# Up projection of sequences three to eight: seven quarter products of 256 columns per pair of chunks in place of two full chunks of 512 columns

## The diff under test

From the third sequence on the up projection works on pairs of chunks. The pair's weights (256 hidden features x 512) and the normalised rows (512 x 512) are cut into quarters, and the product is formed from seven products of quarters or of sums of quarters in place of eight. Each product is four matmuls of 256 columns (two blocks of features, high and low part). The sums of rows are those that keys and values use already. The sums of weight quarters are formed by GpSimd once, in the second sequence, and stored in device memory. They come back as four groups per pair (three of 256 KB, one of 128 KB), each with one slot. Product 1, 6, 7 and 4 add up in region X, 5 and 3 in Y, and 2 stands in Z (banks 4, 5, 6). ScalarE copies X after products 1, 6 and 7 (a snapshot) and after 4, and VectorE adds snapshots to Y or Z. The ReLU then reads the joined sum from SBUF. The first pair runs between the products of keys and values.

```diff
+PRODUCT_GROUP = {1: (0, 0), 2: (0, 2), 5: (1, 0), 6: (1, 2), 4: (2, 0), 3: (2, 2), 7: (3, 0)}
+LAST_OF_GROUP = (2, 6, 3, 7)
+PAIRS = 8
+UP_ORDER = ([(1, 0), (2, 0), (5, 0), (6, 0), (7, 0), (4, 0), (3, 0), (1, 1), (2, 1), (5, 1)]
+            + [(p, j + (p in (1, 2, 5))) for j in range(1, PAIRS) for p in (6, 7, 4, 3, 1, 2, 5)
+               if j + (p in (1, 2, 5)) < PAIRS])
+UP_AT = {product: n + 1 for n, product in enumerate(UP_ORDER)}
+BANK_OF = (7, 4, 5, 6)
...
+            def keep_up_sums(j):
+                sp.wait_ge(up_sum_set, 4 * (j + 1))
+                for dst, src in ((up_store[j, 1], win_hi[:, T4, 1, :]),
+                                 (up_store[j, 2][:, 0:2 * P], win_lo[:, T4, 1, 0:2 * P]),
+                                 (up_store[j, 3][:, 0:2 * P], win_lo[:, T4, 1, 2 * P:])):
+                    sp.dma_start(dst, src.bitcast(F32)).then_inc(up_sum_kept, 16)
...
+            def up_group(j, g):
+                n = D if g < 3 else 2 * P
+                sp.dma_start(up_ring[:, g].rearrange("p k h -> p (k h)")[:, 0:n].bitcast(F32), up_store[j, g][:, 0:n]
+                             ).then_inc(up_in[g], 16)
+            def next_group(b, j, g):
+                sp.wait_ge(up_mm, up_done(b, LAST_OF_GROUP[g], j))
+                up_group((j + 1) % PAIRS, g)
...
+                nc.gpsimd.tensor_tensor(t1, b12, b11, ALU.subtract).then_inc(up_sum_set, 1)
+                nc.gpsimd.tensor_tensor(t3, b22, b12, ALU.subtract).then_inc(up_sum_set, 1)
+                pool.wait_ge(up_sum_set, 4 * j + 1)
+                nc.gpsimd.tensor_tensor(t2, b22, t1.bitcast(F32), ALU.subtract).then_inc(up_sum_set, 1)
+                pool.wait_ge(up_sum_set, 4 * j + 3)
+                nc.gpsimd.tensor_tensor(t4, b21, t2.bitcast(F32), ALU.subtract).then_inc(up_sum_set, 1)
...
...
+                for j in range(1, PAIRS):
+                    snapshot(b, j, 2)
+                    if j < 3:
+                        norms(b, j + 1, False)
+                    snapshot(b, j, 3)
+                    if j == 5 and not last:
+                        roots(b + 3, slice(0, R))
+                    even_high(b, j)
+                    hidden_hi(b, 2 * j)
+                    hidden_hi(b, 2 * j + 1)
+                    if j + 1 < PAIRS:
...
+            def join(b, j, c, rows, region, i):
+                nc.vector.scalar_tensor_tensor(out=rows(full[:, c % 2, :]), in0=region,
+                                               scalar=uscale_c[:, c:c + 1], in1=snap[:, i - 1, :], op0=ALU.mult,
+                                               op1=ALU.add).then_inc(joined, 1)
+            def join_11(b, j):
+                dve.wait_ge(snapped, snap_done(b, j, 1))
+                dve.wait_ge(up_mm, up_done(b, 2, j))
+                if j:
+                    dve.wait_ge(hid_set, b * H + (2 * j - 1))
+                else:
+                    dve.wait_ge(kv_biased, kv_done(b, D5B))
+                join(b, j, 2 * j, low_rows, Z, 1)
+            def join_22(b, j):
+                dve.wait_ge(snapped, snap_done(b, j, 3))
+                if j:
+                    dve.wait_ge(hid_set, b * H + 2 * j)
+                else:
+                    dve.wait_ge(kv_biased, kv_done(b, D6B))
+                join(b, j, 2 * j + 1, high_rows, Y, 3)
+            def join_12(b, j):
+                dve.wait_ge(up_mm, up_done(b, 3, j))
+                join(b, j, 2 * j + 1, low_rows, Y, 2)
+            def summed_lo(b, c):
+                dve.wait_ge(relu_set, b * H + (c + 1))
+                nc.vector.scalar_tensor_tensor(out=hid_lo[:, c % HID_SLOTS, :], in0=full[:, c % 2, :], scalar=0.0,
+                                               in1=hid_hi[:, c % HID_SLOTS, :].bitcast(F32), op0=ALU.max,
+                                               op1=ALU.subtract).then_inc(hid_set, 1)
...
+            def behind_join(base, b, j, last):
+                if j == 1:
+                    products(base, b, 2, 0)
+                if j == 2:
+                    products(base, b, 3, 1)
+                if j == 3:
+                    combine(base, b)
+                if j == 4 and not last:
+                    dve.wait_ge(x_rows_in, b * (16 * R) + 16 * R)
+                    step(row_stats(0, x_rows[0]))
+                    step(row_stats(1, x_rows[1]))
+                if j == 5:
+                    attention_scale(b)
+                    attention_bias(base)
+                    if not last:
+                        next_scales(base, b)
+                if j >= 6 and not last:
+                    normalise_cols(base, b, 2 * (j - 6), False)
+            def behind_split(base, b, j, last):
+                if j < 3:
+                    accumulate(base, b, j + 1)
+                if j == 3:
+                    residual(base, b, 0)
+                if j == 4 and not last:
+                    step(row_stats(2, x_rows[2]))
+                    step(row_stats(3, x_rows[3]))
+                    landed(base, count[0])
+                    moments(base, slice(0, R))
+                if j == 5:
+                    residual(base, b, 1)
+                if j >= 6 and not last:
+                    normalise_cols(base, b, 2 * (j - 6) + 1, False)
...
+                for j in range(PAIRS):
+                    if j:
+                        join_22(b, j)
+                        behind_join(base, b, j, last)
+                    join_12(b, j)
+                    summed_lo(b, 2 * j)
+                    summed_lo(b, 2 * j + 1)
+                    if j + 1 < PAIRS:
+                        join_11(b, j + 1)
+                    behind_split(base, b, j, last)
...
                 product(z, quarter(0, 1, 1), K_LOW, True)
+                pe.wait_ge(out_set, b * R)
+                up_product(b, 1, 0)
                 pe.wait_ge(kv_biased, kv_done(b, D6A))
                 product(x0, quarter(1, 1, 0), T4, False)
+                up_product(b, 2, 0)
                 pe.wait_ge(kv_biased, kv_done(b, D1B))
                 product(x1, summed_quarter(S2, 1), T2, False)
+                up_product(b, 5, 0)
                 pe.wait_ge(kv_biased, kv_done(b, D5A))
                 product(w, summed_quarter(S1, 1), T1, True)
+                up_product(b, 6, 0)
                 pe.wait_ge(kv_biased, kv_done(b, D4B))
                 product(x1, summed_quarter(S3, 1), T3, False)
+                up_product(b, 7, 0)
                 pe.wait_ge(kv_biased, kv_done(b, D3B))
                 product(w, summed_quarter(S4, 1), V_LOW, False)
                 pe.wait_ge(kv_biased, kv_done(b, D6B))
-                product(3, quarter(1, 1, 1), T4, False)
...
+            def up_product(b, p, j):
+                group, at = PRODUCT_GROUP[p]
+                if p in (1, 5, 7, 4):
+                    pe.wait_ge(up_in[group], b * 128 + (16 * j - 192))
+                if p == 1 and j:
+                    pe.wait_ge(copied, b * PAIRS + (j - 2 * PAIRS))
+                if p == 5 and j:
+                    pe.wait_ge(joined, joined_12(b, j - 1))
+                if p == 6:
+                    pe.wait_ge(snapped, snap_done(b, j, 1))
+                if p == 7:
+                    pe.wait_ge(snapped, snap_done(b, j, 2))
+                if p == 4:
+                    pe.wait_ge(snapped, snap_done(b, j, 3))
+                if p == 3:
+                    pe.wait_ge(joined, joined_22(b, j))
+                region = X if p in (1, 6, 7, 4) else Y if p in (5, 3) else Z
+                for k in range(2):
+                    sign = up_ring[:, group, at + k, :]
+                    if p in (1, 2, 4):
+                        rows = high_rows if p == 4 else low_rows
+                        n = k if p == 1 else 2 + k
+                        hi, lo = rows(zt_hi[:, n, :]), rows(zt_lo[:, n, :])
+                    else:
+                        s = {5: S1, 6: S2, 7: S3, 3: S4}[p]
+                        hi, lo = sz_hi[:, s, k, :], sz_lo[:, s, k, :]
+                    mm(region, sign, hi, start=(p in (1, 5, 2) and k == 0), stop=False, skip_group_check=True)
+                    last = mm(region, sign, lo, start=False, stop=(k == 1), skip_group_check=True)
+                last.then_inc(up_mm, 1)
+            def down_half(b, c, rows):
+                if rows[0] == 0:
+                    pe.wait_ge(hid_set, b * H + (c + 1))
+                    pe.wait_ge(down_in[c % RING], b * 64 + (16 * (c // RING + 1) - 128))
+                sign = down_ring[:, c % RING, :]
+                for r in rows:
+                    s = slice(r * P, (r + 1) * P)
+                    mm(banks[r][:], hid_hi[:, c % HID_SLOTS, s], sign, start=(c == 0), stop=False)
+                    last = mm(banks[r][:], hid_lo[:, c % HID_SLOTS, s], sign, start=False, stop=(c == H - 1))
+                if rows[-1] == R - 1:
+                    last.then_inc(down_mm, 1)
...
+            def sequence(b):
+                keys_values_7(b)
+                for j in range(1, PAIRS):
```

(148 more changed lines are left out.)

339 lines of the change are left out of this document (197 added, 142 removed).

## What the kernel has to compute

```python
x = X                                             # (8, 512, 512)
xn = layernorm(x)
up_w, down_w = sign(up_weight), sign(down_weight) # (2048, 512), (512, 2048)
hidden = relu(einsum('bsd,hd->bsh', xn, up_w) * up_scale)
ffn = einsum('bsh,dh->bsd', hidden, down_w) * down_scale * output_scale
QKV = layernorm(xn) @ W_in + b_in                 # K and V are rotated
A = 0.5 * sum_s(cos_sim(K) * cos_sim(V)) + 0.5    # one number for each feature
y = (A * Q) @ W_out + b_out + xn
return x + y + ffn
```

## Baseline

| | |
|---|---|
| median of 3 runs | 827.31 us (826.68 to 827.74) |
| the profiled execution | 827.21 us, span 825.4 us |
| granted TensorE clock | 1.00 |
| PE busy | 814.8 us (99%), 3610 matmuls |
| PEld busy (weight loads) | 671.2 us (81%) |
| DVE busy | 573.8 us (70%) |
| ACT busy | 320.4 us (39%) |
| POOL busy | 145.4 us (18%) |
| DMA | 114.78 MB, mean 139 GB/s |
| chain that ended last | PE 97%, DVE 1% |

### Its profile

One profiled execution on the slowest core, in us unless ns is written; L12 is line 12 of the kernel. 1 busy time (PEld: TensorE's weight loads), 2 busy tenths in 40 slices (PEclk: granted clock), 3 DMA queues, 4 the chain that ended last, 5 costly groups with the idle time before them and its releaser, 6 DMA issues.

```text
span 825.4 us, 11465 instructions
## 1 busy us (share of the span) xinstructions
PE 814.8 (99%) x3610; PEld 671.2 (81%) x3610; DVE 573.8 (70%) x1067; ACT 320.4 (39%) x601; POOL 145.4 (18%) x162
## 2 busy tenths in 40 slices
PE   6999999999999999999999999999999999999998
PEld 4788888888888888888888888888888888888886
DVE  7965776689685685956859568694786856776423
ACT  5575333543443333433424335143341432424332
POOL 3368003002030020400203002130021201121000
PEclk9999999999999999999999999999999999999999
DMA  8387617473136632265223651246512655114411
GB/s 283 103 278 247 215 57 288 123 220 104 52 116 198 170 105 98 97 189 172 80 102 117 188 173 56 102 140 191 167 49 89 183 172 166 51 64 130 146 32 52
DMA packets 62716, 114.78 MB, mean 139 GB/s; under 512 B 7904, under 2 KB 8032, under 8 KB 62688
## 3 DMA queue, kind: packets, MB, share of 16 engines
q1 hardware_dynamic: 62688, 114.43, 43.5%
HBM read 97.60 MB, written 16.81 MB: 139 GB/s over the span
## 4 chain that ended last, share of the span: by engine, by line
PE 97%; DVE 1%; ACT 0%; DMA 0%; SPq 0%; issue 0%
PE bank L1346 14%; PE bank L1360 14%; PE bank L1347 14%; PE bank L1361 14%; PE bank L1229 8%; PE bank L1228 8%; PE bank L1227 8%; PE bank L1284 5%; PE bank L1286 5%; PE bank L1285 5%; PE bank L1368 1%; PE bank L1241 0%; DMA res<-in_w_in 0%; DVE win_lo L897 0%; PE bank L1234 0%; ACT win_hi L621 0%
## 5 line engine op out<-in xcount | busy, mean ns | idle before, releaser
L1346 PE MATMUL bank<-zt_hi,up_ring 128*128 128x512 f32 x480 | 187.7, 391 | 0.0
L1347 PE MATMUL bank<-zt_lo,up_ring 128*128 128x512 f32 x480 | 186.9, 389 | 0.0
L1040 DVE TENSOR_TENSOR hid_lo<-full,hid_hi 128x512 fp32r<-128x512 f32 x128 | 95.1, 747 | 121.3 <-ACT hid_hi L712 120.8
L711 ACT ACTIVATE full<-bank,uscale_c 128x512 f32<-128x512 f32 x128 | 88.1, 689 | 231.4 <-PE bank L1347 231.1
L1360 PE MATMUL bank<-down_ring,hid_hi 128*128 128x512 f32 x416 | 161.9, 389 | 0.0
L1361 PE MATMUL bank<-down_ring,hid_lo 128*128 128x512 f32 x416 | 161.9, 389 | 0.0
L1347 PEld LDWEIGHTS bank<-zt_lo,up_ring 128*128 128x128 f32 x480 | 90.1, 188 | 18.6
L1346 PEld LDWEIGHTS bank<-zt_hi,up_ring 128*128 128x128 f32 x480 | 90.1, 188 | 18.5
L698 ACT ACTIVATE junk<-kvb 128x512 bf16<-128x512 f32 x64 | 40.4, 631 | 164.1 <-DVE kvb L920 134.7
L1360 PEld LDWEIGHTS bank<-down_ring,hid_hi 128*128 128x128 f32 x416 | 78.1, 188 | 17.1 <-DVE hid_lo L1040 0.9
L1361 PEld LDWEIGHTS bank<-down_ring,hid_lo 128*128 128x128 f32 x416 | 78.1, 188 | 16.1
(11 more groups left out here) (188 smaller groups left out, 1435.6 us busy)
## 6 DMA issues: line engine op xcount, KB each, us to landing
up_ring<-up_store SPq DMA_DIRECT2D x108, 256.0 KB, 2.6
down_ring<-down_store SPq DMA_DIRECT2D x96, 256.0 KB, 2.6
res<-in_x SPq DMA_DIRECT2D x8, 1024.0 KB, 5.2
out<-res SPq DMA_DIRECT2D x32, 256.0 KB, 2.0
xz<-in_x_cols SPq DMA_DIRECT2D x6, 1024.0 KB, 5.7
xz<-in_up SPq DMA_DIRECT2D x16, 256.0 KB, 3.9
xz<-in_down SPq DMA_DIRECT2D x14, 256.0 KB, 4.3
kvb<-in_x SPq DMA_DIRECT2D x14, 256.0 KB, 3.5
```

Of the source, the lines that this page charges most:

```text
L711: nc.scalar.activation(full[:, c % FULL_SLOTS, :], bank[:], ACT.Relu, scale=uscale_c[:, c:c + 1])
L1040: nc.vector.tensor_tensor(hid_lo[:, c % HID_SLOTS, :], full[:, c % FULL_SLOTS, :], hid_hi[:, c % HID_SLOTS, :].bitcast(F32), ALU.subtract) ...
L1346: mm(bank[:], sign[:, k, :], zt_hi[:, k, :], start=(k == 0), stop=False)
L1347: last = mm(bank[:], sign[:, k, :], zt_lo[:, k, :], start=False, stop=(k == K - 1))
```

## Expected

The prediction took TensorE to bound the kernel where the change acts. From 827.3 us it took off 12.7 for shorter matmuls and added 2 for waits, giving about 816.5 us, with a range of 807 to 830 us.

## Measured

Slower: a run takes 3.0% more time than it did.

The kernel after took 852.06 us (851.51 to 854.01) against 827.49 us for the kernel before. The ratio is 1.0304, with a 95% interval of 1.0291 to 1.0317. The forecast was 816.5 us, in a range of 807 to 830 us.

The account below looks back on a forecast made before the run.

Parts of the forecast that it names:

- TensorE as the bound, busy all the time: In one sequence of the loop, TensorE was read as busy for 106.00 of 106.00 us, so it bounds the kernel.
- The distance of the 256-column matmuls: In the up projection, matmul to matmul was taken as 120 ns, between 101 to 126 ns and a recorded load of 188.
- The saving of 0.26 us per pair: In the up projection, 28 matmuls of 256 columns take 3.36 us per pair against 3.62; 12.7 us less over 48 pairs.
- Copies and joins at about 0.45 us: Three joins and four copies per pair, about 0.45 us each; VectorE gains some 11 us per sequence, within 32 us idle.
- The 106 us that the forecast read as one sequence: The loop stretch of 106.00 us taken as one sequence, with VectorE busy for 73.79 us and ScalarE for 36.54.
- Two microseconds for all waits: Some waits show where VectorE normalises the next rows between two joins; 2 us put on them in all.
- The strongest other side: Chain from product 3 to the next pair's product 6 outlasts its cover; TensorE waits 0.35 us per pair, 833 us; slower: 0.20.

## Looking back

### Why the prediction was wrong

The forecast was 816.5 us, faster; the kernel took 852.1, slower. The main cause: the seven products did shorten TensorE's work, by about 13 us, but TensorE is held up some 35 us more than before, and only about 1 us of this lies in the products' own chain of joins and copies. With three groups of waits taken out (weight sums not formed; VectorE's residuals, the steps that prepare the rows to be added to the output, moved; SyncE's queue no longer standing between the store of the next rows' scales and their read-back) and every product, copy and join left in place, the kernel took 824.9 us in place of 852.1, against 827.0 us for the kernel before in the same runs.

- **TensorE as the bound, busy all the time: true of the kernel before only.** In the kernel after it was busy for 99.56 of the 102.50 us of a loop sequence.
- **The distance of the 256-column matmuls, put at 120 ns: right.** The trace shows 0.120 us, against 226.5 ns for 512 columns. The weight load, recorded as 190 ns, does not set it.
- **The saving of 0.26 us per pair: about right.** The last sequence of the kernel has nothing to prepare for a next one. There the eight pairs should save 2.1 us, and the sequence took 98.30 us against 99.88, 1.58 us less, three quarters of it.
- **Copies and joins at about 0.45 us: right, slightly low.** They took 0.474 and 0.480 us. The 106 us that the forecast read as one sequence are longer than one, which took 99.9; in that VectorE was busy for 71.0 us before, and in the 102.5 us of a sequence after for 80.3, so its load does fit. What failed is when it works: the two residuals put between the last pair and the read-out of the down projection, beside GpSimd's sums of rows, made the output projection wait 0.7 and 1.0 us per loop sequence. With the same instructions moved a few pairs earlier the kernel took 842.9 us, 9.2 less.
- **Two microseconds for all waits: this is the step that failed.** From start to start, the delays come to 36.1 us after and 1.6 before, 34.5 more. They are not where the forecast looked, at joins delayed by the normalisation of the next rows. About 14 us are delays of products, most of them waits for weights from memory; 10 us are delays of the output projection in the loop; 9 us lie in the second sequence. Some 3 us of all this are matmuls at a granted clock of 0.50 after two of the pauses.
- **Transfers: not priced at all.** The up weights had four slots, each reloaded some 13 us ahead of its use; now a group has one slot: product 3 of the sixth pair is done with it at about 498.4 us, and product 4 of the next pair is due at about 504.4 us. Once per loop sequence SyncE's queue stands still until the scales of the next rows have been stored, and then sends their broadcast and all weights at once, so that a group is late by 1.5 to 2.2 us. With this wait out, the broadcast taken from scales already in memory and the bytes the same, the kernel took 840.5 us, 11.5 less. Putting the late group ahead of the broadcast gave nothing (854.3 us): the delay moved to the scales, to the next group and to other products.
- **The second sequence: not priced either.** Forming the weight sums there made it 111.5 us long, from 102.5. Without them it took 102.5 us again, and the kernel 842.2. Letting the scales pass the wait for the sums gave only 2.3 us back (849.7 us): ScalarE's queue waits for the stored sums too, 7.03 us there, and the down projection behind it.
- **The strongest other side, the chain from product 3 over join, ReLU and snapshot to product 6: it did not cause the loss.** The forecast put 833 us on it, by 0.35 us in each pair. The high-part matmuls that multiply sums of rows, product 6 among them, wait 0.2 us in the view of waits, and that for a transfer. From start to start one product per sequence is some 0.1 us late behind a join, and the matmul behind it 0.1 us more, 1.1 us in all. The chain has little slack, though: with the late group put ahead of the broadcast, products waited 1.5 us for snapshots and 1.2 us for joins.

The sum by the trace: 12.7 us saved, 36.1 - 1.6 = 34.5 us of delays more, 24.5 us longer in the span. This leaves 2.7 us. With the delays left out, matmuls of 512 columns lie 0.2288 us apart on average in the fifth sequence after, and 0.2269 us before; over some 308 of them in each of six sequences this is about 3.5 us. The 224 matmuls of 256 columns lie 0.1191 us apart and give about 1.2 us back. The 2.3 us together come near what is left; why the distances differ was not tried.

Two things stay open. With the three causes out the kernel was 2 us faster than before, not 12.7: some 10 us of delays were left, the largest of them waits of 0.8 to 1.4 us for weight groups, and they were not taken apart. How much of the late groups is due to single slots by themselves is not shown either, as a second slot was not tried.

### What to carry to other kernels

Before trading TensorE's work for partial sums, price what the trade asks of the queues: who reloads each buffer, how much slack one slot leaves, and which in-order queue will stand in a wait ahead of that reload. An engine's total load says little: the same VectorE instructions cost 9 us more in one place than a few pairs earlier. Work that is done only once can cost most of what the repeated part saves: forming the sums took 9 us against a saving of 13.

### What the runs showed of the hardware

- Beside GpSimd's adds in SBUF, two small VectorE steps took 0.67 us each, about as long as one add (0.73 us); with the adds left out they took 0.16 us. Two steps of a residual, on 512 columns, took 1.51 and 1.67 us beside GpSimd's sums of rows, and 0.54 and 0.69 us a few pairs earlier with no GpSimd instruction beside them. The Trainium skill, "SBUF — State Buffer", section "SBUF: two separate sides", says of the port pair that the two engines share that it is an exclusive lock, held for the whole instruction, and that "the other fully blocks". The trace agrees for the small steps: each starts 0.09 us after an add and ends 0.03 us behind it.
- Up weights took 2.6 us to land in the median before. In the kernel after, the group that follows the idle stretch and the broadcast took 4.67 us. Such a stretch is not the only thing that makes a transfer slow: with it taken out, together with the other two causes, a group that went out behind a load of columns took 7.27 us.
- After TensorE's pause of 2.69 us in the second sequence, and again after one of 1.9 us in the third, the granted clock stood at 0.50 (1.2 GHz, the lower of its two levels) for 3.4 us. The starts of 512-column matmuls were then 0.43 us apart. Other pauses of 1.9 and 2.0 us did not do this.
